# A decoder layer with routed experts on one core: the product in the search for routing weights moves from VectorE to POOL

## The chip, the cores and the metric

The kernel runs on one core of a Trainium2 chip. The time is device microseconds of that core for one execution. The core's engines are named as in the profile: PE multiplies matrices, DVE and ACT and POOL work on rows of 128 partitions, SP only issues transfers. POOL also issues indirect transfers: an instruction `DMA_INDIRECT` takes row addresses from SBUF and sends 128 rows to 128 places in HBM.

## The reference, cut to what matters

A decoder layer for 64 sequences of 64 tokens (4096 tokens of width 256): self-attention, cross-attention with 16 heads, and a mixture of 64 experts of which each token takes 8. The last part is the one that the change touches:

```python
logits = x @ gate_w.T
topv, topi = jax.lax.top_k(logits, TOP_K)            # 8 of 64 experts
rw = softmax(topv)                                   # the routing weights
gate, up = split(einsum('nh,eih->nei', x, gu_w))
inter_w = silu(gate) * up * W[:, :, None]            # W: rw spread over 64 experts, 0 elsewhere
out = einsum('nei,ehi->nh', inter_w, dp_w) + shared expert
```

## The kernel before, in words

The program has three stages. The attention stage takes 32 tiles of 128 tokens; for each tile it finds the 8 experts of a token, gives each pair of token and expert a slot in a buffer in HBM that is sorted by expert, and copies the token's row into its 8 slots (POOL, 8 `DMA_INDIRECT` a tile, L573).

The expert stage, which the change touches, runs 176 steps of two blocks of 128 slots: 160 sparse steps (two blocks of slots of the routed experts) and 16 shared steps (two blocks of plain tokens for the shared expert, two at the start and one behind every 11 sparse steps, 14 in all). A variable s numbers all steps and n the sparse ones alone. The engines go through the steps as a pipeline. In PE's turn s it turns the rows of step s (L1664), multiplies with the gate and up weights of step s-1 (L1682), turns the result of step s-2 (L1690) and projects step s-3 into `bank_y` (L1701, L1703). DVE in its turn s matches the rows of step s with their tokens (`match_row` L1814, `name_row` L1822), makes the product of step s-1 (`gate_inner` L1840), copies the projection of step s-3 into a ring of results `y` (`copy_y` L1849, for shared steps L1854) and makes the target rows of step s (`bound_row` L1832). POOL sends the two blocks of a sparse step's result to the rows of `expert_out_scratch` (`scatter`, two `DMA_INDIRECT` at L1623). A scatter of step s waits until `y` holds the step, its targets are there, and PE has projected step s+1 (`y_ready` of s+2).

Two rings couple DVE to POOL. The ring `y` has HELD = 8 places: `copy_y(s)` waits until the scatter (or store) of the result that held the place has landed. The ring of targets has 8 places: `bound_row` of sparse step n waits until the scatter of sparse step n-8 has landed.

In the same stage DVE finds the weight of each of a token's 8 slots, for a later use (`find_weights`). For each of 32 tiles it compares the 64 expert slots of a token with its 8 sorted slots (128x512, L1871), multiplies by the 64 weights (128x512, L1876), and sums over the 64 (L1881). One of these three instructions stands at the end of each DVE turn from sparse step 24 on, so that a tile takes three sparse steps and the search ends with step 119. SP loads the slots and weights (`metas`) in four parts behind steps 4, 16, 60 and 88.

The last stage loads the 8 results of each token from `expert_out_scratch`, which needs every scatter landed, weighs and sums them, normalises and stores.

Of the kernel before, what the change touches and what calls it, by code (L numbers as in the profile page):

```python
# [11 lines left out]
ALU = mybir.AluOpType  # L12
ACT = mybir.ActivationFunctionType
AX = mybir.AxisListType

P = 128
# [3 lines left out]
TILES = N // P  # L20
# [3 lines left out]
EXPERTS, INNER, TOP_K = 64, 64, 8  # L24
# [16 lines left out]
SPARSE_STEPS = (N * TOP_K // P + EXPERTS) // 2  # L41
STEPS = SHARED_STEPS + SPARSE_STEPS
# [1368 lines left out]
x_in0 x_in1 x_in2 x_in3 x_in4 x_in5 x_in6 x_in7  # L1411
x_turned x_copied gate_up_done silu_done gated inner_turned inner_copied y_ready y_copied
row_matched row_named row_bounded
y_stored0 y_stored1 y_stored2 y_stored3 y_stored4 y_stored5 y_stored6 y_stored7
y_scattered0 y_scattered1 y_scattered2 y_scattered3 y_scattered4 y_scattered5 y_scattered6 y_scattered7
slots_as_float w_matched w_kept w_summed
""".split()

# [1 line left out]
def expert_phase(nc, sig, end, out, slot_d, row_d, meta_d, y_d, shared_d, place_d, first_d, bound_d, count, jump, w8, gu, dp,  # L1420
                 places, rows, slot_of, weights, scattered, down):

    with ExitStack() as stack:
        def sb(name, shape, dt=F32):
            return stack.enter_context(nc.sbuf_tensor(name, shape, dt))
# [20 lines left out]
        silu = [sb(f"silu{n}", [P, 2, INNER]) for n in range(2)]  # L1446
        inter = [sb(f"inter{n}", [P, 2, INNER]) for n in range(2)]
        inter_t = [sb(f"inter_t{n}", [P, P]) for n in range(2)]
        HELD = 8
        y = [sb(f"y{n}", [P, 2, D]) for n in range(HELD)]  # L1450

        beyond = sb("outside", [P, 2 * SPARSE_STEPS], U32)
# [7 lines left out]
        slots = sb("slots", [P, TILES, TOP_K], U32)  # L1460
        slots_f = slots[:, :, :].bitcast(F32)
        metas = sb("metas", [P, TILES // 2, 2 * EXPERTS])
        shared_kept = sb("shared_kept", [P, 2 * KEPT, D])
        w_match = sb("w_match", [P, TOP_K, EXPERTS])

        def bank(name, n):
            return stack.enter_context(nc.psum_tensor(name, [P, n, 512], F32))
# [7 lines left out]
        for n in range(SPARSE_STEPS):  # L1475
            order.append(("sparse", n))
            if n % 11 == 10 and n // 11 < later:
                order.append(("shared", SHARED_FIRST + n // 11))
        META_STEPS, META_TILES = (4, 16, 60, 88), TILES // 4
        steps_of = {step: s for s, step in enumerate(order)}  # L1480

        def sparse(s):
            return order[s][0] == "sparse"

        def number(s):
            return order[s][1]
# [4 lines left out]
        def y_free(s):  # L1491

            while s >= 0 and stays(s):
                s -= HELD
            if s < 0:
# [106 lines left out]
        @block.gpsimd  # L1602
        def _(pool):
            nc.gpsimd.memset(identity[:, :], 0.0).then_inc(sig["identity_zeroed3"], 1)
            pool.wait_ge(sig["identity_zeroed3"], 1)
            nc.gpsimd.affine_select(out=identity[:, :], in_=identity[:, :], compare_op=ALU.not_equal, fill=1.0,
                                    base=0, pattern=[[-1, P]], channel_multiplier=1).then_inc(sig["identity_made3"], 1)
            nc.gpsimd.memset(minus_half[:, :], -0.5).then_inc(end["constants4"], 1)

            def fill(out, pattern, base, step):  # L1610
                nc.gpsimd.iota(out, pattern, base=base, channel_multiplier=step,
                               allow_small_or_imprecise_dtypes=True).then_inc(sig["numbered"], 1)

            fill(part[:, :], [[0, 1]], 0, 1)
            fill(column[:, :], [[1, TOP_K]], 0, 0)

            def scatter(s):
                n = number(s)
                pool.wait_ge(sig["y_copied"], s + 1)
                pool.wait_ge(sig["row_bounded"], n + 1)  # L1620
                pool.wait_ge(sig["y_ready"], min(s + 2, STEPS))
                for j in range(2):
                    nc.gpsimd.indirect_dma_start(  # L1623
                        out=y_d[:, :],
                        out_offset=bass.IndirectOffsetOnAxis(ap=target[n % 8][:, j:j + 1], axis=0),
                        in_=y[s % HELD][:, j, :], in_offset=None, bounds_check=N * COLS - 1, oob_is_err=False)\
                        .then_inc(sig[f"y_scattered{s % HELD}"], 16)

            for s in range(STEPS):
                if sparse(s):  # L1630
                    scatter(s)
            for n in range(HELD):
                pool.wait_ge(sig[f"y_scattered{n}"], 32 * sum(sparse(s) for s in range(n, STEPS, HELD)))

            def root(t):
                pool.wait_ge(end["var"], t + 1)
                nc.gpsimd.tensor_tensor(rs[:, t % 4:t % 4 + 1], ve[:, t % 4:t % 4 + 1], minus_half[:, :], ALU.pow)\
                    .then_inc(end["rstd"], 1)

            pool.wait_ge(end["constants4"], 1)  # L1640
            for t in range(TILES):
                root(t)
# [146 lines left out]
        def _(dve):  # L1789
# [66 lines left out]
                                                          ALU.mult, ALU.add)  # L1856
                last.then_inc(sig["y_copied"], 1)

            def find_weights(n):

                t, stage = n // 3, n % 3
                if n % (3 * META_TILES) == 0:
                    part_of = n // (3 * META_TILES)
                    dve.wait_ge(sig["metas_in"], 16 * (part_of + 1))
                    dve.wait_ge(sig["slots_in"], 16 * (part_of + 1))
                    own = slice(t, t + META_TILES)
                    nc.vector.tensor_copy(slots_f[:, own, :], slots[:, own, :]).then_inc(sig["slots_as_float"], 1)
                    dve.wait_ge(sig["slots_as_float"], part_of + 1)
                wide = [P, TOP_K, EXPERTS]
                if stage == 0:  # L1870
                    nc.vector.tensor_tensor(w_match[:, :, :], metas[:, t % (2 * META_TILES), 0:EXPERTS].unsqueeze(1).to_broadcast(wide),  # L1871
                                            slots_f[:, t, :].unsqueeze(2).to_broadcast(wide), ALU.is_equal)\
                        .then_inc(sig["w_matched"], 1)
                elif stage == 1:
                    dve.wait_ge(sig["w_matched"], t + 1)
                    nc.vector.tensor_tensor(w_match[:, :, :], w_match[:, :, :],  # L1876
                                            metas[:, t % (2 * META_TILES), EXPERTS:].unsqueeze(1).to_broadcast(wide), ALU.mult)\
                        .then_inc(sig["w_kept"], 1)
                else:
                    dve.wait_ge(sig["w_kept"], t + 1)  # L1880
                    nc.vector.tensor_reduce(w8[:, t, :], w_match[:, :, :], AX.X, ALU.add).then_inc(sig["w_summed"], 1)  # L1881

            for s in range(STEPS + 3):
                now = s < STEPS and sparse(s)
                if now and number(s) == 0:
                    table_slots()
                if now:
                    match_row(s)
                if 0 <= s - 1 < STEPS:
                    gate_inner(s - 1)  # L1890
                if now:
                    name_row(s)
                if 0 <= s - 3 < STEPS:
                    copy_y(s - 3)
                if now:
                    bound_row(s)
                n = number(s) - 24 if now else None
                if now and 0 <= n < 3 * TILES:
                    find_weights(n)

            def chain(t, k):
                if k == 0:
# [85 lines left out]
```

## Time and profile before

The kernel takes 1561.42 us (median of 3 runs, 1560.5 to 1565.2). The profiled execution took 1559.32 us, its span is 1557.6 us.

| engine | busy us in the span | share | instructions |
|---|---|---|---|
| PE matmul | 1409.1 | 90% | 9324 |
| DVE | 1147.6 | 74% | 3731 |
| ACT | 781.7 | 50% | 2649 |
| POOL | 1001.0 | 64% | 991 |

The shares are means over three stages with different limits. For the change only the expert stage counts, which lies between about 1015 and 1455 us of the span. In it a busy share of an engine has to be read together with the gaps between its instructions: the profile counts neither issuing nor waiting as busy, so an engine at 77% may have no free time at all. What ended a gap stands in brackets at the end of a timeline row; "issue" means that nothing in the profile was waited for.

### The profile page before, as it was taken

Reading aid. Unit: us, or ns where it says so; the run is one execution under the profiler, and the core shown is the slowest. Engines: PE = TensorE matmul, PEld = TensorE weight load, DVE = VectorE, ACT = ScalarE, POOL = GpSimd, SP = SyncE. Lnnn points to the kernel's source line nnn. Section 1 sums busy time; section 2 is a strip of 40 time slices with the busy share of each in tenths; the row PEclk is TensorE's granted clock in tenths of the full one; section 3 lists DMA queues with packets and bytes.
Section 4 is the critical chain, followed back from the end, with each engine's and each line's share of the span. In section 5 each row is a group of like instructions: output and inputs, shape, how many; then the busy total and the mean of one; then the engine's idle time right before and its main releaser. Section 6 shows DMA issues by size and latency. Waiting matters only on the chain. (4 is left out here: it accounts for less than half of the span.)

```text
span 1557.6 us, 35026 instructions
## 1 busy us (share of the span) xinstructions
PE 1409.1 (90%) x9324; PEld 1157.4 (74%) x9324; DVE 1147.6 (74%) x3731; ACT 781.7 (50%) x2649; POOL 1001.0 (64%) x991
## 2 busy tenths in 40 slices
PE   3789999999999999999999998389999999999587
PEld 2678888888888888888888887267777767776354
DVE  2477887878878878878888785545888787665488
ACT  3456556565565645564655644034444444444354
POOL 3427777777777767677777765437777777777322
PEclk7699999999999989999999998589999999999799
DMA  8332332332323312212222128677888877885897
GB/s 285 110 128 77 103 116 79 107 103 98 118 76 103 111 51 77 75 54 81 68 66 83 51 68 202 261 205 242 243 253 255 244 242 230 254 246 161 316 421 305
DMA packets 184341, 247.99 MB, mean 159 GB/s; under 512 B 30796, under 2 KB 160921, under 8 KB 179748
## 3 DMA queue, kind: packets, MB, share of 16 engines
q1 hardware_dynamic: 150820, 171.55, 35.3%
q0 software_dynamic: 27648, 69.28, 12.0%
q10 hardware_dynamic: 5760, 5.87, 1.1%
q8 instruction: 45, 0.74, 0.2%
q14 instruction: 68, 0.56, 0.1%
HBM read 136.98 MB, written 117.98 MB: 164 GB/s over the span
## 5 line engine op out<-in xcount | busy, mean ns | idle before, releaser
L573 POOL DMA_INDIRECT slot_scratch<-xrow x256 | 273.7, 1069 | 197.7 <-DVE xrow L1225 73.4
L1623 POOL DMA_INDIRECT expert_out_scratch<-y,targets x320 | 319.2, 998 | 119.3 <-issue 69.7
L860 ACT ACTIVATE q_work<-q_work 128x128 f32<-128x128 f32 x512 | 151.2, 299 | 132.1 <-DVE q_work L1058 132.1
L1682 PE MATMUL bank_g<-gu,x_turned 128*128 (+1 forms) x1408 | 193.9, 281 | 6.1 <-issue 2.8
L1741 ACT ACTIVATE x_turned<-bank_x 128x512 f32<-128x512 f32 x176 | 105.1, 597 | 184.5 <-PE bank_x L1664 171.3
L764 PE MATMUL bank_d<-wo_w,o2t 128*128 128x256 f32 x1536 | 194.8, 287 | 3.0 <-DVE o2t L977 3.0
L764 PEld LDWEIGHTS bank_d<-wo_w,o2t 128*128 128x128 f32 x1536 | 189.1, 194 | 3.1 <-DVE o2t L977 3.1
L1682 PEld LDWEIGHTS bank_g<-gu,x_turned 128*128 128x128 f32 x1408 | 172.8, 193 | 16.6 <-issue 15.0
L522 POOL TENSOR_TENSOR q_rs<-q_ve,minus_half 128x8 f32<-128x8 f32 x64 | 105.6, 1650 | 91.2 <-DVE q_ve L1048 90.7
L628 PE MATMUL bank_c<-wq_w,x1t 128*128 128x512 f32 x576 | 145.6, 398 | 3.3 <-DVE x1t L977 2.8
L1664 PE MATMUL bank_x<-identity,x_rows 128*128 128x128 f32 x704 | 116.9, 290 | 25.6 <-DMA x_rows<-token_row_scratch 25.6
L1664 PEld LDWEIGHTS bank_x<-identity,x_rows 128*128 128x128 f32 x704 | 75.5, 143 | 83.2 <-issue 79.7
L729 PE MATMUL bank_c<-k2t,stage_b 128*128 128x64 f32 x1024 | 130.4, 290 | 0.0
L628 PEld LDWEIGHTS bank_c<-wq_w,x1t 128*128 128x128 f32 x576 | 108.7, 193 | 25.7 <-DVE x1t L977 3.2
L1701 PE MATMUL bank_y<-dp,inter_t 64*128 (+1 forms) x352 | 123.0, 429 | 5.0 <-ACT inter_t L1756 2.5
L729 PEld LDWEIGHTS bank_c<-k2t,stage_b 128*128 128x128 f32 x1024 | 126.7, 205 | 0.6 <-issue 0.3
L1703 PE MATMUL bank_y<-dp,inter_t 64*128 64x256 f32 x352 | 123.0, 430 | 0.0
L1849 DVE COPY y<-bank_y 128x512 f32<-128x512 f32 x160 | 110.6, 691 | 14.8 <-PE bank_y L1703 5.2
L1840 DVE TENSOR_TENSOR inter<-silu,bank_g 128x128 f32<-128x128 f32 x176 | 50.5, 287 | 88.4 <-ACT silu L1748 82.5
L860 ACT ACTIVATION_READ_ACCUMULATOR q_work<-q_work 128x1 f32 x512 | 97.0, 190 | 0.0
L977 DVE TENSOR_TENSOR o2t<-bank_d,o2t 128x512 fp32r<-128x512 f32 x128 | 81.9, 682 | 10.6 <-ACT o2t L848 10.6
L1748 ACT ACTIVATE silu<-bank_g 128x128 f32<-128x128 f32 x176 | 48.9, 278 | 71.9 <-PE bank_g L1682 70.1
(253 smaller groups left out, 3189.4 us busy)
## 6 DMA issues: line engine op xcount, KB each, us to landing
x_rows<-slot_scratch SPq DMA_DIRECT2D x320, 136.0 KB
results<-expert_out_scratch SPq DMA_DIRECT2D x32, 1024.0 KB, 8.8
slot_scratch<-zeros SPq DMA_DIRECT2D x16, 816.0 KB, 4.5
dp<-in_down SPq DMA_DIRECT2D x161, 64.0 KB
slot_scratch<-zeros SPq DMA_DIRECT2D x8, 1088.0 KB, 7.7
gu<-in_gate_up SPq DMA_DIRECT2D x11, 768.0 KB, 9.5
expert_out_scratch<-y,targets POOLq DMA_INDIRECT x320
token_row_scratch<-xrow SPq DMA_DIRECT2D x32, 136.0 KB, 1.8
```

What stands on the lines that cost most here:

```text
L522: nc.gpsimd.tensor_tensor(out_, base, minus_half[:, 0:width], ALU.pow).then_inc(sig[done], 1)
L573: nc.gpsimd.indirect_dma_start(out=slot_d[:, :], out_offset=bass.IndirectOffsetOnAxis(ap=xrow[slot][:, SLOT8 + k:SLOT8 + k + 1].bitcast(U3 ...
L628: last = nc.tensor.matmul(target, left[a][:, c, :], right(b, c), start=(n == 0 and c == 0), stop=(n == len(PASSES) - 1 and c == C - 1))
L729: last = nc.tensor.matmul(bank_c[:, n, p * S:(p + 1) * S], q2t[:, n, 2 * p:2 * p + 2, :].rearrange("p h s -> p (h s)"), k2t[:, p // 2, n * ...
L764: last = nc.tensor.matmul(bank_d[:, 0, 0:D], o2t[a][:, h, :], wo_w[b][:, h, :], start=(n == 0 and h == 0), stop=(n == len(PASSES) - 1 and ...
L860: last = nc.scalar.activation(q2s[:, h, :], q2[:, h, :], ACT.Square, accum_out=q2_ss[:, h:h + 1])
L1623: nc.gpsimd.indirect_dma_start(out=y_d[:, :], out_offset=bass.IndirectOffsetOnAxis(ap=target[n % 8][:, j:j + 1], axis=0), in_=y[s % HELD][ ...
L1664: mm = nc.tensor.transpose(bank_x[:, s % 2, (2 * j + c) * P:(2 * j + c + 1) * P], x_in[s % 8][:, j, c * P:(c + 1) * P], identity[:, :])
L1682: mm = nc.tensor.matmul(bank_g[:, s % 2, j * P:(j + 1) * P], xt[s % 2][:, j, c, :], w, start=(c == 0), stop=(c == C - 1))
L1701: nc.tensor.matmul(bank_y[:, 0, 0:D], inter_t[s % 2][0:INNER, :], dp[0:INNER, bass.ds(own, D)], start=True, stop=True)
L1703: nc.tensor.matmul(bank_y[:, 1, 0:D], inter_t[s % 2][INNER:P, :], dp[INNER:P, ring * D:(ring + 1) * D], start=True, stop=True).then_inc(si ...
L1849: nc.vector.tensor_copy(y[s % HELD][:, :, :], bank_y[:, :, 0:D])\
```

## The change

The product of the weight search leaves DVE. POOL makes it, in four pieces of 2x64 = 128 columns for each tile, one piece behind each pair of scatters of the sparse steps 24 to 151. DVE keeps the comparison and the sum; both now stand in every fourth sparse step, the sum of a tile in sparse step 32 + 4t, which is eight sparse steps behind its comparison, and the comparison of the tile two further on directly behind it. The buffer of the search, `w_match`, is doubled, and the ring `y` gets 7 places instead of 8. The third and fourth loads of `metas` stand behind steps 76 and 110 instead of 60 and 88. The sum waits for the fourth piece of its tile; the comparison waits for the sum of the tile two before.

```diff
-        HELD = 8
+        HELD = 7
-        w_match = sb("w_match", [P, TOP_K, EXPERTS])
+        w_match = [sb(f"w_match{n}", [P, TOP_K, EXPERTS]) for n in range(2)]
-        META_STEPS, META_TILES = (4, 16, 60, 88), TILES // 4
+        META_STEPS, META_TILES = (4, 16, 76, 110), TILES // 4
+        WEIGHED_FROM, SUMMED_LATER = 24, 8
...
-            for s in range(STEPS):
-                if sparse(s):
-                    scatter(s)
+            def keep_weights(t, piece):
+                own = slice(piece * TOP_K // 4, (piece + 1) * TOP_K // 4)
+                home = w_match[t % 2]
+                meta = metas[:, t % (2 * META_TILES), EXPERTS:].unsqueeze(1).to_broadcast([P, TOP_K // 4, EXPERTS])
+                pool.wait_ge(sig["w_matched"], t + 1)
+                nc.gpsimd.tensor_tensor(home[:, own, :], home[:, own, :], meta, ALU.mult).then_inc(sig["w_kept"], 1)
+
+            for n in range(SPARSE_STEPS):
+                scatter(steps_of["sparse", n])
+                m = n - WEIGHED_FROM
+                if 0 <= m < 4 * TILES:
+                    keep_weights(m // 4, m % 4)
...
+            def match_weights(t):
+                if t % META_TILES == 0:
+                    float_slots(t // META_TILES)
+                dve.wait_ge(sig["slots_as_float"], t // META_TILES + 1)
+                if t >= 2:
+                    dve.wait_ge(sig["w_summed"], t - 1)
...
-                elif stage == 1:
-                    dve.wait_ge(sig["w_matched"], t + 1)
-                    nc.vector.tensor_tensor(w_match[:, :, :], w_match[:, :, :],
-                                            metas[:, t % (2 * META_TILES), EXPERTS:].unsqueeze(1).to_broadcast(wide), ALU.mult)\
-                        .then_inc(sig["w_kept"], 1)
...
+            def sum_weights(t):
+                dve.wait_ge(sig["w_kept"], 4 * t + 4)
+                nc.vector.tensor_reduce(w8[:, t, :], w_match[t % 2][:, :, :], AX.X, ALU.add).then_inc(sig["w_summed"], 1)
...
-                n = number(s) - 24 if now else None
-                if now and 0 <= n < 3 * TILES:
-                    find_weights(n)
+                m = number(s) - WEIGHED_FROM if now else -1
+                if m >= SUMMED_LATER and m % 4 == 0 and (m - SUMMED_LATER) // 4 < TILES:
+                    sum_weights((m - SUMMED_LATER) // 4)
+                if m >= 0 and m % 4 == 0 and m // 4 < TILES:
+                    match_weights(m // 4)
```

On POOL, around sparse step 24, before the change (two scatters a row; y0, y2 and so on are places of the ring):

```order
L1623 DMA expert_out_scratch<-y2,targets 32768x256 x2
L1623 DMA expert_out_scratch<-y3,targets 32768x256 x2
L1623 DMA expert_out_scratch<-y4,targets 32768x256 x2
L1623 DMA expert_out_scratch<-y5,targets 32768x256 x2
L1623 DMA expert_out_scratch<-y6,targets 32768x256 x2
```

And the same place with the change:

```order
L1624 DMA expert_out_scratch<-y6,targets 32768x256 x2
L1624 DMA expert_out_scratch<-y0,targets 32768x256 x2
L1635 TENSOR_TENSOR w_match0<-w_match0,metas 128x128
L1624 DMA expert_out_scratch<-y1,targets 32768x256 x2
L1635 TENSOR_TENSOR w_match0<-w_match0,metas 128x128
L1624 DMA expert_out_scratch<-y2,targets 32768x256 x2
L1635 TENSOR_TENSOR w_match0<-w_match0,metas 128x128
L1624 DMA expert_out_scratch<-y3,targets 32768x256 x2
L1635 TENSOR_TENSOR w_match0<-w_match0,metas 128x128
```

Nothing was taken out of POOL's queue; from here on each pair of scatters but the last eight has a product of 128 columns behind it, 128 of them in all.

On DVE, the turns of sparse steps 24 and 25 before the change (the comparison of tile 0 ends the first, its product the second):

```order
L1832 SCALAR_TENSOR_TENSOR targets<-named0,outside 128x2
L1867 CAST slots<-slots 128x64
L1871 TENSOR_TENSOR w_match<-metas,slots 128x512
L1814 SCALAR_TENSOR_TENSOR match1,matched1<-x_rows5,slot_of,column 128x8 x2
L1840 TENSOR_TENSOR inter0<-silu0,bank_g 128x128
L1822 TENSOR_TENSOR named1<-matched1,x_rows5 128x2
L1849 COPY y2<-bank_y 128x512
L1832 SCALAR_TENSOR_TENSOR targets<-named1,outside 128x2
L1876 TENSOR_TENSOR w_match<-w_match,metas 128x512
```

And the end of the turn of sparse step 32 with the change, where DVE sums tile 0 and compares tile 2:

```order
L1824 SCALAR_TENSOR_TENSOR match0,matched0<-x_rows4,slot_of,column 128x8 x2
L1850 TENSOR_TENSOR inter1<-silu1,bank_g 128x128
L1832 TENSOR_TENSOR named0<-matched0,x_rows4 128x2
L1859 COPY y5<-bank_y 128x512
L1842 SCALAR_TENSOR_TENSOR targets<-named0,outside 128x2
L1888 TENSOR_REDUCE w8<-w_match0 128x8
L1882 TENSOR_TENSOR w_match0<-metas,slots 128x512
```

The 32 products of 128x512 are gone from DVE, and the sum, which came right behind DVE's own product, now stands behind a wait for POOL, with the comparison and all later turns queued behind it.

## Rows read from the trace of the kernel before

**Rows 1.** Busy us (instructions) of PE, PEld, DVE, ACT, POOL by stretch; clock, DMA share, GB/s

```profile
1100.00:1150.00 50.00, 49.91 (x376) 38.15 (x374) 42.67 (x188) 23.05 (x66) 38.49 (x38) 1.00 0.84 254
1350.00:1400.00 50.00, 49.36 (x370) 37.58 (x368) 30.24 (x163) 22.60 (x65) 38.12 (x40) 1.00 0.83 250
1400.00:1450.00 50.00, 38.82 (x281) 28.30 (x281) 24.60 (x124) 16.81 (x50) 38.12 (x40) 0.93 0.63 189
```

**Rows 2.** Groups of POOL's scatters: busy us, mean ns, then idle us before them

```profile
L1623 POOL DMA_INDIRECT expert_out_scratch<-y,targets x320 | 319.2, 998 | 119.3 <-issue 69.7 <-DVE targets L1832 31.7 <-PE bank_y L1703 13.7
```

**Rows 3.** Timeline of POOL: start us, us; in brackets the idle before

```profile
1034.29 0.99 POOL L1623 DMA_INDIRECT expert_out_scratch<-y,targets  x1 [18.75 <-DVE targets L1832]
...
1453.09 0.98 POOL L1623 DMA_INDIRECT expert_out_scratch<-y,targets  x1 [0.30 <-issue]
```

**Rows 4.** Chain that ended last, behind the last scatter: start us, us, what

```profile
1453.09 2.09 DMA expert_out_scratch<-y,targets
1455.26 4.74 DMA results<-expert_out_scratch
```

**Rows 5.** Timeline of PE, the turning of two successive steps

```profile
1204.85 0.66 PE L1664 MATMUL bank_x<-identity,x_rows 128*128 128x128 f32 x4
1207.11 0.66 PE L1664 MATMUL bank_x<-identity,x_rows 128*128 128x128 f32 x4
```

**Rows 6.** Groups of POOL's products and other instructions by shape

```profile
L548 POOL TENSOR_TENSOR q_work<-q_work,q_rs 128x1024 f32<-128x1024 f32 x32 | 60.8, 1899 | 2.5
L554 POOL TENSOR_TENSOR k2s<-k,k_rs 128x512 f32<-128x512 f32 x32 | 33.3, 1041 | 2.5
L537 POOL TENSOR_TENSOR x_n<-x_g,beta_b 128x256 f32<-128x256 f32 x32 | 23.3, 727 | 2.5
L515 POOL TENSOR_TENSOR wkv_w<-stage_b,wkv_w 128x2048 fp32r<-128x2048 f32 x1 | 4.5, 4525 | 10.9 <-ACT wkv_w L848 10.9
L1606 POOL TENSOR_SCALAR_AFFINE_SELECT identity<-identity 128x128 f32<-128x128 f32 x1 | 0.3, 294 | 0.1
```

**Rows 7.** Timeline of POOL in the attention stage, sums between scatters

```profile
787.38 0.97 POOL L573 DMA_INDIRECT slot_scratch<-xrow  x1 [0.30 <-issue]
788.37 1.31 POOL L562 TENSOR_TENSOR v<-v_new,bkv_b 128x512 f32<-128x512 f32 x1
790.04 0.99 POOL L573 DMA_INDIRECT slot_scratch<-xrow  x1 [0.36 <-issue]
...
816.53 1.31 POOL L562 TENSOR_TENSOR v<-v_new,bkv_b 128x512 f32<-128x512 f32 x1
818.13 0.99 POOL L573 DMA_INDIRECT slot_scratch<-xrow  x1 [0.29 <-issue]
```

**Rows 8.** Timelines of DVE and POOL, the first and the last long scatter

```profile
1089.78 0.69 DVE L1871 TENSOR_TENSOR w_match<-metas,slots 128x512 f32<-128x512 f32 x1
1090.03 1.29 POOL L1623 DMA_INDIRECT expert_out_scratch<-y,targets  x1 [0.30 <-issue]
...
1330.17 1.25 POOL L1623 DMA_INDIRECT expert_out_scratch<-y,targets  x1 [0.30 <-DVE targets L1832]
```

**Rows 9.** Groups of DVE's instructions in the search and the targets

```profile
L1814 DVE SCALAR_TENSOR_TENSOR match<-x_rows,slot_of,column 128x8 f32<-128x8 uint32 x320 | 59.3, 222 | 0.3 <-issue 0.3
L1832 DVE SCALAR_TENSOR_TENSOR targets<-named,outside 128x2 uint32<-128x2 uint32 x160 | 25.0, 157 | 25.6 <-DMA expert_out_scratch<-y,targets 23.2 <-issue 2.1
L1876 DVE TENSOR_TENSOR w_match<-w_match,metas 128x512 f32<-128x512 f32 x32 | 22.0, 687 | 0.0
L1871 DVE TENSOR_TENSOR w_match<-metas,slots 128x512 f32<-128x512 f32 x32 | 21.9, 685 | 0.1
```

**Rows 10.** Timeline of DVE around its longest wait for a landing

```profile
1300.68 0.68 DVE L1849 COPY y<-bank_y 128x512 f32<-128x512 f32 x1
1304.48 0.16 DVE L1832 SCALAR_TENSOR_TENSOR targets<-named,outside 128x2 uint32<-128x2 uint32 x1 [3.13 <-DMA expert_out_scratch<-y,targets]
```

**Rows 11.** The same columns in the five us behind that wait

```profile
1305.00:1310.00 5.00, 3.69 (x16) 2.86 (x17) 4.00 (x19) 0.88 (x2) 3.85 (x4) 0.66 0.59 174
```

More of the change, by code:

```diff
@@ L1413 @@
 row_matched row_named row_bounded
-y_stored0 y_stored1 y_stored2 y_stored3 y_stored4 y_stored5 y_stored6 y_stored7
-y_scattered0 y_scattered1 y_scattered2 y_scattered3 y_scattered4 y_scattered5 y_scattered6 y_scattered7
+y_stored0 y_stored1 y_stored2 y_stored3 y_stored4 y_stored5 y_stored6
+y_scattered0 y_scattered1 y_scattered2 y_scattered3 y_scattered4 y_scattered5 y_scattered6
 slots_as_float w_matched w_kept w_summed
@@ L1857, in copy_y @@
                 last.then_inc(sig["y_copied"], 1)
[L1859 to L1868, printed above, removed]
-                wide = [P, TOP_K, EXPERTS]
[L1870 to L1873, printed above, removed]
-                elif stage == 1:
-                    dve.wait_ge(sig["w_matched"], t + 1)
-                    nc.vector.tensor_tensor(w_match[:, :, :], w_match[:, :, :],
-                                            metas[:, t % (2 * META_TILES), EXPERTS:].unsqueeze(1).to_broadcast(wide), ALU.mult)\
-                        .then_inc(sig["w_kept"], 1)
-                else:
-                    dve.wait_ge(sig["w_kept"], t + 1)
-                    nc.vector.tensor_reduce(w8[:, t, :], w_match[:, :, :], AX.X, ALU.add).then_inc(sig["w_summed"], 1)
@@ new lines, in float_slots @@
+            def float_slots(part_of):
+                dve.wait_ge(sig["metas_in"], 16 * (part_of + 1))
+                dve.wait_ge(sig["slots_in"], 16 * (part_of + 1))
+                own = slice(part_of * META_TILES, (part_of + 1) * META_TILES)
+                nc.vector.tensor_copy(slots_f[:, own, :], slots[:, own, :]).then_inc(sig["slots_as_float"], 1)
+            def match_weights(t):
[4 more added lines that the diff above has]
+                    dve.wait_ge(sig["w_summed"], t - 1)
+                wide = [P, TOP_K, EXPERTS]
+                nc.vector.tensor_tensor(w_match[t % 2][:, :, :],
+                                        metas[:, t % (2 * META_TILES), 0:EXPERTS].unsqueeze(1).to_broadcast(wide),
+                                        slots_f[:, t, :].unsqueeze(2).to_broadcast(wide), ALU.is_equal)                    .then_inc(sig["w_matched"], 1)
```

## The prediction

> **What bounds the kernel now.** I read first the busy time of the engines in stretches of the expert stage, then POOL's own group and timeline, then the chain of waits at the stage's end.
>
> In the stretches PE looks like the bound: 49.9 of 50 us from 1100 us on and 49.4 from 1350 us on [rows 1]. POOL stands at 38.5 and 38.1 us, which looks like room for 11 us. It is none. POOL's time is the same in three stretches that differ in everything else: in the first DVE runs the search (42.7 us busy), in the second the search is over (30.2 us), in the third PE has run out of work and is down to 38.8 us; POOL does 38 to 40 scatters in each. What paces it lies in POOL itself: behind each scatter of 0.97 us stands a gap of 0.30 us in which it waited for nothing [rows 3]. The sum over the stage says it exactly. From the first scatter at 1034.29 us to the end of the last at 1454.07 us are 419.8 us [rows 3]. The 320 scatters are busy for 319.2 us and idle for 119.3 us, of which 18.75 us lie before the first [rows 2, 3]: 100.5 us within the stage, and 319 gaps of 0.30 us are 95.7 us of that. Real waiting on POOL is 4.8 us in 420. POOL works without a pause, and the last stage waits for it: the chain goes from the last scatter's landing at 1455.2 us to the load of the results [rows 4].
>
> PE is near, but it isn't the bound. A step takes it 2.26 us from one turning to the next [rows 5]; with 176 steps for 160 sparse ones that is 2.49 us for each pair of scatters, against 419.8/160 = 2.62 us on POOL.
>
> **The change part by part.** *Pieces on POOL*: 128 products of 128 columns, one behind each pair of scatters (the order of POOL's queue, shown with the change). The trace has none of this shape, so I go by POOL's two-input instructions of other widths [rows 6]. A line through 256 columns (727 ns) and 2048 (4525 ns) rises by 2.12 ns a column and gives 456 ns at 128. A line through the two products with a broadcast operand, 512 (1041 ns) and 1024 columns (1899 ns), gives 1041 - 384 x 1.68 = 397 ns. Bounds: 294 ns, the 128x128 select with one input, and 727 ns, twice the columns. The new product reads two rows of distinct numbers as the first pair does, so I take 456 ns: 128 x 0.456 = 58.4 us.
>
> *Gaps*: in the attention stage sums stand between scatters. A sum starts 0.02 us after the scatter before it ends, and the scatter behind it starts 0.36 or 0.29 us after the sum ends [rows 7]. So the 0.30 us gap stays in front of the scatter and the piece is laid beside it: (0.36 + 0.29)/2 + 0.02 - 0.30 = 0.045 us more, 128 x 0.045 = 5.8 us; bounds 0 and 10.
>
> The GPSIMD Engine Reference of the Trainium skill (section Performance versus the Vector engine) gives 4497 ns for a two-input addition of 2048 columns, with some 2.6 cycles of 1.2 GHz a column. Worked out from these figures, as an estimate, 128 columns cost 4497 - 1920 x 2.6/1.2 = 337 ns, and the pieces 43 us instead of 58; the row of 4525 ns agrees with the page's 2048 columns, the row of 727 ns lies far above its slope.
>
> *The product leaves DVE*: 32 x 0.687 us = 22 us [rows 9]. This lies beside POOL's work, and DVE isn't late: it waits itself, 23.2 us, for landings of scatters. It buys nothing directly. One thing it does give: where DVE's 128x512 comparison or product is under way as a scatter starts, the scatter takes longer, 1.29 us at 1090.03 us with the comparison begun 0.25 us earlier. There are 24 scatters above 1.05 us, the first and the last of them in [rows 8], all behind these two instructions; the mean of 998 ns against 973 makes it 320 x 0.025 = 8 us in all [rows 2]. One of two such instructions goes and the comparison stays: half of it, -4 us; bounds 0 and -8.
>
> *Collisions of the pieces*: if POOL's pieces wait for DVE's instructions as these scatters do, and for all of them that read two operands from SBUF (per sparse step two at L1814 and two of 0.16 us, and a quarter of a comparison, [rows 9]), a piece meets one in three cases out of ten and waits half its length: some 0.044 us, 5.6 us in all. The rows show no such wait behind the short ones, so between 0 and 5.6; I take 2.
>
> SBUF — State Buffer of the Trainium skill (section SBUF: two separate sides) states such a rule: DVE with two inputs from SBUF and a GpSimd instruction that reads SBUF share a port pair, held by one of them for its whole instruction while the other is blocked. The long scatters agree (1.29 against 0.97 us); by it the 5.6 us would be due in full, and the sum 3.6 us higher.
>
> *The sum waits for POOL*: DVE's turn of sparse step n now stops until POOL is through with step n-5. Behind it are queued the comparison, then the next turn's `match_row`, `gate_inner` and `copy_y`, and PE waits for `gate_inner`. Does POOL itself run dry then? When it releases DVE, two more sparse steps are ready for it (`y` and `y_ready` of n-4 and n-3 need nothing of the stopped DVE): 2 x (2.56 + 0.50) = 6.1 us of work. Before its next copy is made DVE needs the sum (as long as the product), the comparison (0.69 us each), two matches of 0.22 us and the copy of 0.68 us [rows 9, 10], with the two short ones about 3.2 us, and PE for the projection behind it at most a turn of 2.26 us: 5.5 us. So POOL goes on. The trace has a stop of this kind: DVE waited 3.13 us for a landing until 1304.48 us, PE's granted clock fell from full (2.4 GHz) to half (1.2 GHz) behind it, 0.66 as the mean of the next five us, and POOL was busy 3.85 us of these five [rows 10, 11], as much as ever. Cost 0; the cover gone, it is the second rival.
>
> *Ring of 7, later loads*: in DVE's turn s the copy, which is three steps behind, waits for the scatter of step s-10 (before: s-11), the targets in the same turn for that of eight sparse steps back; the targets stay the tighter wait. The third load of `metas` is wanted at sparse step 88, the fourth at 120, both more than ten steps behind their issue. Cost 0.
>
> *Sum*: 58.4 + 5.8 - 4 + 2 = 62.2 us on POOL's unbroken line. Own execution: 1559.32 + 62 = 1621.5 us. The median of the runs lies 2.1 us above that execution: 1561.4 + 62 = 1623.6, said as 1623 us.
>
> What is late next is still POOL: 4 x (2.62 + 0.49) = 12.4 us a tile, against 4 x 2.49 = 10 us of PE.
>
> **Rivals.** *A: the pieces go into the gaps.* If the 0.30 us before a scatter is sequencer time that a piece can lie beside, a piece costs 0.456 - 0.30 = 0.16 us (20 us in all) and at 294 ns or less nothing; with the longer scatters gone (-4 to -8) the kernel would then be faster, 1555 us. It decides from a piece of some 0.33 us downward. For it: nothing in the profile is waited for in the gap. Against it: a sum in just this place left a gap of 0.29 and 0.36 us behind it [rows 7]. Faster 0.02; the part way (about 1580) falls outside the range too, 0.03.
>
> *B: POOL runs dry behind each stop.* DVE stops in each of the 32 tiles, PE idles, its clock falls to half as in [rows 11], and the projection that POOL needs comes late. In [rows 11] PE lost 5 x (1 - 0.66) = 1.7 us by the clock: 32 x 1.7 = 54 us at most, of which POOL's 6.1 us of ready work cover a part, so 1636 to 1677 us, 1650 if half of it is covered. For it: the clock fell after a stop of 3.13 us, and 12.4 - 10 us a tile make stops of 2.4 us the rule. Against it: POOL showed nothing of it then. 0.13.
>
> *C: the pieces are cheaper than the line through two distinct operands says*, between the select's 294 ns and the broadcast line's 397 ns, with no new gap and no collisions: 37.6 to 50.8 us of pieces, less 4, so 1595 to 1608 us, most likely the upper end, where the nearer rows are. For it: the new product has a broadcast operand too. Against it: that operand repeats a row, not one number. 0.22. (By the page's 337 ns it would be 1600 us.)
>
> **How the numbers follow.** Forecast 0.60, C 0.22, B 0.13, A and its part way 0.05. The forecast's own range is 1612 to 1636 us. The range of 8 in 10 reaches into C below and into B above: 1604 to 1648 us. No case but A brings a time at or under that of before; 0.3% (5 us), about what a measurement of this kernel tells from none, is far from the others: faster 0.02, same 0.02, slower 0.96.
>
> **What would show it.** Right: POOL's new group of 128 products at 0.40 to 0.50 us; scatters still 0.97 us with 0.30 us gaps, one more gap of that size behind each piece; POOL's line from first to last scatter at about 482 us with a few us of real waiting; PE's busy share in the stage down to eight or nine tenths; DVE's wait for landings nearly gone and a new one of 60 to 80 us in front of the sum, ended by POOL's piece; fewer long scatters. Wrong: gaps in front of scatters behind pieces far under 0.30 us (A), waits of POOL for `y` or PE of a us or more in every fourth step (B), or pieces above 0.6 us.

## The result, and the profile after

The changed kernel takes 1604.8 us (median of 10 runs, 1593.2 to 1608.6) against 1561.6 us (10 runs, 1557.7 to 1565.2): a ratio of 1.0267, interval 1.0242 to 1.0293. That is 42 to 43 us more, where the forecast said 62: by the ratio 1603.1 us on the 1561.4 that the forecast started from, just under the low end of its wide range (1604) and well under the forecast's own 1612 to 1636. The sign and the engine were right, the size wasn't.

The page's shares first (busy us, share, instructions), which alone would mislead here too:

```profile
PE 1430.6 (89%) x9324; PEld 1168.9 (73%) x9324; DVE 1147.2 (71%) x3699; ACT 783.9 (49%) x2649; POOL 1060.1 (66%) x1119
```

POOL is at 66%, and it is still the bound. Two stretches of the expert stage in the columns of [rows 1]:

```profile
1100.00:1150.00 50.00, 45.65 (x310) 33.77 (x306) 31.18 (x143) 19.29 (x55) 40.71 (x49) 0.93 0.71 214
1400.00:1450.00 50.00, 44.67 (x313) 33.39 (x314) 34.16 (x150) 19.17 (x55) 41.77 (x52) 0.97 0.70 210
```

PE, busy for 49.9 us of the first stretch before, is down to 45.7, and at 1400 us, where it had run out of work, it still has some. POOL does 40.7 and 41.8 us against 38.1 to 38.5. PE now goes at POOL's pace.

POOL's two groups (busy us, mean ns, idle us before them), which answer to [rows 2]:

```profile
L1624 POOL DMA_INDIRECT expert_out_scratch<-y,targets x320 | 316.8, 990 | 102.7 <-issue 63.8 <-DVE targets L1842 29.9 <-PE bank_y L1713 6.4
L1635 POOL TENSOR_TENSOR w_match<-w_match,metas 128x128 f32<-128x128 f32 x128 | 61.6, 481 | 1.9
```

And POOL's timeline, with the first and last scatter and, between them, a piece with the scatters around it, to be read against [rows 3]:

```profile
1039.00 1.00 POOL L1624 DMA_INDIRECT expert_out_scratch<-y,targets  x1 [18.45 <-DVE targets L1842]
...
1200.85 0.98 POOL L1624 DMA_INDIRECT expert_out_scratch<-y,targets  x1 [0.30 <-issue]
1201.84 0.49 POOL L1635 TENSOR_TENSOR w_match<-w_match,metas 128x128 f32<-128x128 f32 x1
1202.49 1.02 POOL L1624 DMA_INDIRECT expert_out_scratch<-y,targets  x1 [0.17 <-issue]
...
1502.53 0.98 POOL L1624 DMA_INDIRECT expert_out_scratch<-y,targets  x1 [0.30 <-issue]
```

From the start of the first scatter to the end of the last are now 464.5 us; before they were 419.8: 44.7 more, where the forecast had 482 us. (The two profiled executions differ by 48.0; the other 3.3 us lie outside this line. Its first scatter starts 4.7 us later, behind an attention stage whose code is the same, and that start lies anywhere between 1027.6 and 1039.3 us in the traces of this case. Below, POOL's line is therefore compared, and totals only as medians.)

What is in the 44.7 us: the pieces, 61.6 us. The scatters, 2.4 us less. The pauses, 86.1 us in all instead of 100.6: 14.5 us less, although there are 128 instructions more to pause for. The timeline shows why. In front of a scatter that follows a scatter POOL still pauses for 0.30 us; in front of one that follows a piece it pauses for 0.17 us, in 126 of 128 cases. A piece shortens the pause behind it by 0.13 us, where the forecast had it lengthen that pause a little.

DVE's groups in the search and around it (columns as in [rows 9]):

```profile
L1882 DVE TENSOR_TENSOR w_match<-metas,slots 128x512 f32<-128x512 f32 x32 | 22.7, 708 | 3.0
L1888 DVE TENSOR_REDUCE w<-w_match 128x8 f32<-128x512 f32 x32 | 21.9, 684 | 38.9 <-POOL w_match L1635 38.9
L1842 DVE SCALAR_TENSOR_TENSOR targets<-named,outside 128x2 uint32<-128x2 uint32 x160 | 26.9, 168 | 0.0
L1832 DVE TENSOR_TENSOR named<-matched,x_rows 128x2 uint32<-128x2 f32 x160 | 33.2, 207 | 0.0
L1824 DVE SCALAR_TENSOR_TENSOR match<-x_rows,slot_of,column 128x8 f32<-128x8 uint32 x320 | 69.6, 254 | 0.0
L1850 DVE TENSOR_TENSOR inter<-silu,bank_g 128x128 f32<-128x128 f32 x176 | 50.2, 285 | 113.2 <-ACT silu L1758 109.7 <-issue 3.3
```

One of its stops in front of the sum, in DVE's timeline, and the comparison behind it:

```profile
1199.41 0.69 DVE L1888 TENSOR_REDUCE w<-w_match 128x8 f32<-128x512 f32 x1 [1.80 <-POOL w_match L1635]
1200.20 0.69 DVE L1882 TENSOR_TENSOR w_match<-metas,slots 128x512 f32<-128x512 f32 x1
```

DVE's wait for landings (23.2 us, [rows 9]) is gone, and a new wait of 38.9 us for POOL's pieces stands before the sum, as the forecast described it, if smaller than its 60 to 80 us. It costs POOL next to nothing: POOL's waits beyond its usual pauses add up to 4.8 us over the stage, where they were 3.6 us before (counted from the medians, 0.304 us before; 0.305 us, and 0.165 us behind a piece, with the change).

The stage's end is the same chain as [rows 4], 49 us later (start us, us, what):

```profile
1502.53 2.09 DMA expert_out_scratch<-y,targets
1504.62 0.02 SPq L1590
1504.64 0.04 issue
1504.68 4.64 DMA results<-expert_out_scratch
```

### The profile page after: what moved, and what is told of

It reads as the page before. It is cut to its first block and busy times, and to the rows that moved or that the text cites. A ratio compares the mean times of both kernels' runs of the same rounds, so it can differ in the third digit from the quotient of the medians.

```text
span 1605.6 us, 35152 instructions
## 1 busy us (share of the span) xinstructions
PE 1430.6 (89%) x9324; PEld 1168.9 (73%) x9324; DVE 1147.2 (71%) x3699; ACT 783.9 (49%) x2649; POOL 1060.1 (66%) x1119
## 5 line engine op out<-in xcount | busy, mean ns | idle before, releaser
L1692 PE MATMUL bank_g<-gu,x_turned 128*128 (+1 forms) x1408 | 200.0, 287 | 8.3 <-issue 5.7
L1692 PEld LDWEIGHTS bank_g<-gu,x_turned 128*128 128x128 f32 x1408 | 177.1, 197 | 22.3 <-issue 20.2
```

Source lines behind the costliest of these rows:

```text
L1692: mm = nc.tensor.matmul(bank_g[:, s % 2, j * P:(j + 1) * P], xt[s % 2][:, j, c, :], w, start=(c == 0), stop=(c == C - 1))
```

## The experiments

The theory at the start: the whole loss is the pieces' time on POOL's unbroken line, each at its 0.48 us less 0.13 us that the pause behind it gives back. The rivals: the loss comes by the couplings (the smaller ring, the later loads, the sum that waits), or the pauses were misread. Each ratio below is to the kernel before as it ran beside that experiment (medians of 1559.1 to 1560.3 us).

**The change without its pieces.** POOL's products are left out; ring, loads, double buffer and the new places of sum and comparison stay.

```diff
-                if 0 <= m < 4 * TILES:
-                    keep_weights(m // 4, m % 4)
...
-                dve.wait_ge(sig["w_kept"], 4 * t + 4)
+                dve.wait_ge(sig["w_matched"], t + 1)
```

> The changed kernel without POOL's 128 products (the routing weights are not multiplied in; the sum waits for DVE's comparison instead). Theory: all of the cost is POOL's own line, so it falls back to the line of before or a few us under it, since only one of two long DVE instructions is left to lengthen scatters: 412 to 420 us from the first scatter to the last, 1553 to 1562 us in all. Rival: the wait of the sum for POOL, the ring of 7 or the later loads cost something by themselves: above 1566 us.

Measured: 1556.5 us, ratio 0.9981 (0.9963 to 0.9998). The group of its scatters:

```profile
L1624 POOL DMA_INDIRECT expert_out_scratch<-y,targets x320 | 314.8, 984 | 121.5 <-issue 69.2 <-DVE targets L1840 28.4 <-PE bank_y L1711 14.9
```

And the first and last of them in POOL's timeline:

```profile
1036.07 0.99 POOL L1624 DMA_INDIRECT expert_out_scratch<-y,targets  x1 [18.68 <-DVE targets L1840]
...
1452.78 0.97 POOL L1624 DMA_INDIRECT expert_out_scratch<-y,targets  x1 [0.31 <-issue]
```

The line is 417.7 us, 2.1 less than before; scatters average 984 ns instead of 998, and one of the two DVE instructions behind which they grew long is gone (10 above 1.05 us instead of 24). That is as expected: all of the loss is the pieces.

**The smaller ring alone**, in the kernel before:

```diff
-        HELD = 8
+        HELD = 7
```

> The kernel before with a ring of 7 results instead of 8 and nothing else. Theory: the ring of 8 targets is the tighter wait, so nothing changes: 417 to 421 us from the first scatter to the last, the time of before within 0.2%. Rival: DVE's copies now wait for landings, and POOL loses a us here and there: 422 us or more.

Measured: 1559.5 us, ratio 1.0004 (0.9981 to 1.0027), a line of 419.5 us (before 419.8). The ring costs nothing.

**Each piece twice.** A second product of the same operands, into a tile that is not used in this stage, stands ahead of each piece.

```diff
+                pool.wait_ge(sig["w_aside"], 4 * t + piece)
+                aside = xrow[0][:, 0:2 * EXPERTS].rearrange("p (k e) -> p k e", k=2)
+                nc.gpsimd.tensor_tensor(aside, home[:, own, :], meta, ALU.mult).then_inc(sig["w_aside"], 1)
```

> Each piece twice: POOL makes the product once into a tile that nothing reads and then as in the changed kernel. Theory: the first product behind a scatter gets back 0.13 us of the 0.30 us gap, the second gets nothing back, so 128 second products cost 0.48 to 0.50 us each, 61 to 64 us more than the changed kernel (the first 128 cost 44): 1664 to 1670 us. Rival: a product costs some 0.35 us wherever it stands, and the line was shortened by something else: about 45 us more, 1650 us.

Measured: 1650.6 us, ratio 1.060 (1.056 to 1.0641); the line is 513.8 us, 49.3 more than with single pieces. POOL's timeline:

```profile
1205.38 0.47 POOL L1637 TENSOR_TENSOR xrow<-w_match,metas 128x128 f32<-128x128 f32 x1
1205.80 0.46 POOL L1638 TENSOR_TENSOR w_match<-w_match,metas 128x128 f32<-128x128 f32 x1
1206.42 1.01 POOL L1624 DMA_INDIRECT expert_out_scratch<-y,targets  x1 [0.17 <-issue]
```

The first product on a pair costs 44.7/128 = 0.35 us, the second 49.3/128 = 0.385. The pause of 0.17 us is there once, so the second gives nothing back there; but two products in a row overlap by 0.06 us in the records (the mean over 128), and each is a little shorter (476 and 469 ns). The theory's rise of 61 us or more was too high; 49.3 us lies near the rival's 45, and the time is the rival's 1650. That the 0.13 us is given back once for each group of products rests on the rows, which show one short pause for two products, and not on this time.

**Half as many pieces of twice the width**, one behind every second pair:

```diff
-                own = slice(piece * TOP_K // 4, (piece + 1) * TOP_K // 4)
+                own = slice(piece * TOP_K // 2, (piece + 1) * TOP_K // 2)
...
-                if 0 <= m < 4 * TILES:
-                    keep_weights(m // 4, m % 4)
+                if 0 <= m < 4 * TILES and m % 2:
+                    keep_weights(m // 4, m % 4 // 2)
```

> 64 pieces of 256 columns, one behind every second pair of scatters, in place of 128 pieces of 128. Theory: each costs 0.73 us + 0.02 - 0.13, 40 us in all, so 38 to 41 us over the kernel before: 1597 to 1602 us, with gaps of 0.17 us behind a piece. Rival: the gap behind a product grows with its length (0.17 us behind 0.48 us, about 0.3 behind 1.31 us in the attention stage): 0.2 us or more behind 0.73 us, 1601 to 1608 us.

**One piece of 512 columns for each tile**, behind every fourth pair:

```diff
-                own = slice(piece * TOP_K // 4, (piece + 1) * TOP_K // 4)
+                own = slice(0, TOP_K)
...
-                if 0 <= m < 4 * TILES:
-                    keep_weights(m // 4, m % 4)
+                if 0 <= m < 4 * TILES and m % 4 == 3:
+                    keep_weights(m // 4, 0)
```

> The changed kernel with one product of 512 columns on POOL for each tile (behind every fourth pair of scatters) instead of four of 128. Theory: behind a product the pause of POOL is 0.17 us whatever the product's length, so each costs its duration, about 1.3 us, plus 0.02, less the 0.13 us by which the pause is shorter: 32 x 1.2 = 38 us, POOL's line from first to last scatter 456 to 458 us. Rival: the pause behind a product as long as the attention stage's sum (1.31 us) is again 0.29 to 0.36 us; then 32 x 1.33 = 43 us and a line of 461 us or more.

Measured: halves 1595.0 us, ratio 1.0232 (1.02 to 1.0264), a line of 456.1 us; wholes 1594.6 us in a single run, a line of 456.0 us. The wholes meet their theory. The halves are a little cheaper than theirs (36.3 us on the line instead of 38 to 41): no scatter is above 1.05 us there, and the scatters' 5.6 us less were not in it. POOL's timeline with the halves:

```profile
1210.21 0.75 POOL L1635 TENSOR_TENSOR w_match<-w_match,metas 128x256 f32<-128x256 f32 x1
1211.13 1.01 POOL L1624 DMA_INDIRECT expert_out_scratch<-y,targets  x1 [0.17 <-PE bank_y L1713]
```

And with the wholes:

```profile
1213.74 1.28 POOL L1635 TENSOR_TENSOR w_match<-w_match,metas 128x512 f32<-128x512 f32 x1
1215.19 1.01 POOL L1624 DMA_INDIRECT expert_out_scratch<-y,targets  x1 [0.17 <-issue]
```

The pause is 0.17 us behind a product of 0.48, 0.75 and 1.28 us, so its length doesn't set it. The third is as long as the sums of the attention stage, behind which [rows 7] show 0.36 and 0.29 us: what made those longer isn't the length of the product before them. The groups of the products, of the halves and then of the wholes:

```profile
L1635 POOL TENSOR_TENSOR w_match<-w_match,metas 128x256 f32<-128x256 f32 x64 | 48.0, 749 | 0.7
```

```profile
L1635 POOL TENSOR_TENSOR w_match<-w_match,metas 128x512 f32<-128x512 f32 x32 | 41.3, 1290 | 0.4
```

Wider pieces cost less in all (61.6, 48.0 and 41.3 us) and give back less often. Between halves and wholes the 6.7 us of cheaper products meet 32 x 0.13 = 4.2 us less given back, 1.7 us more of real waits on POOL and 0.9 us of longer scatters.

**The shortest product**: the kernel without pieces, with a fill of one column behind each pair.

```diff
+                    pool.wait_ge(sig["w_kept"], m)
+                    nc.gpsimd.memset(aside[:, :], 0.0).then_inc(sig["w_kept"], 1)
```

> As the kernel without pieces (the routing weights are not multiplied in), but with a fill of one column, about 0.1 us, behind each of the same 128 pairs of scatters. Theory: 0.02 + 0.10 + 0.17 us fit into the 0.30 us that stand between two scatters anyway, so it takes the time of the kernel without pieces within 2 us. Rival: the gap in front of a scatter stays 0.30 us behind so short an instruction, and the 0.13 us are only hidden by a longer one: 128 x 0.12 = 15 us more.

Measured: 1554.1 us, ratio 0.9978 (0.9961 to 0.9995), a line of 415.4 us (417.7 without the fills).

```profile
1205.06 0.97 POOL L1625 DMA_INDIRECT expert_out_scratch<-y,targets  x1 [0.30 <-issue]
1206.01 0.14 POOL L1643 MEMSET aside<- 128x1 f32 x1
1206.34 0.97 POOL L1625 DMA_INDIRECT expert_out_scratch<-y,targets  x1 [0.19 <-DVE targets L1844]
1207.62 0.97 POOL L1625 DMA_INDIRECT expert_out_scratch<-y,targets  x1 [0.31 <-issue]
```

The fill begins 0.02 us before the scatter's record ends, so 0.14 + 0.19 us leave 0.31 us from scatter to scatter, the usual pause: 128 instructions of 0.13 us cost nothing. Some 0.13 us of a pause between scatters can hold other work of POOL; the products, which are longer, got no more than that back.

**What made the attention stage's pauses longer.** The first idea was an instruction of the sequencer: there a wait of its own, for DVE's masked scores, stands between the sum and the scatter. So such a wait, with the count-up that belongs to it, was put ahead of each scatter behind a piece. (What it waits for is a count of 1, which was reached long before.)

```diff
+                m = n - 1 - WEIGHED_FROM
+                if 0 <= m < 4 * TILES:
+                    wait_alone(pool, sig["w_matched"], pool.snap(reached, min_val=1, max_val=1), sig["w_held"])
```

> The changed kernel with one more wait and count-up in POOL's sequencer ahead of the scatters behind a piece; the wait's count stands in a register, as in the loop of the attention stage, and has long been reached. Theory: in the attention stage it is this kind of instruction, not the sum in front, that makes the gap 0.28 to 0.36 us, so the gap behind a piece grows from 0.17 to 0.28 to 0.36 us: 14 to 24 us more from the first scatter to the last than the 464.5 us of the changed kernel. Rival: the gap there comes from the longer sum or from its data; then it stays 0.17 us and the line 464 to 466 us.

Measured: 1605.0 us, ratio 1.0278 (1.0248 to 1.0309), a line of 468.9 us, and the pause stayed what it was:

```profile
1207.03 0.47 POOL L1638 TENSOR_TENSOR w_match<-w_match,metas 128x128 f32<-128x128 f32 x1
1207.66 1.01 POOL L1627 DMA_INDIRECT expert_out_scratch<-y,targets  x1 [0.17 <-issue]
```

The idea fell: the line is 4.4 us longer than the changed kernel's in a few real waits, not in the pauses, so one wait more, for something long done, costs nothing here. Next the attention stage's own wait was taken out of the changed kernel:

```diff
-                at(d, scores_masked)
```

> The changed kernel without the extra constant wait for the masked scores that POOL has in the attention step between a sum and the scatter behind it. Theory: this extra instruction is what lengthens the pause behind the attention stage's sums to 0.28 to 0.36 us; without it they show 0.16 to 0.18 us. Rival: the pause comes from something else in that stage (its scatters' operands, the engine's other work), and most stay at 0.28 us or more. Either way the time stays within 0.3% of the changed kernel's and the 128 pauses behind the pieces stay at 0.17 us.

Measured: 1605.9 us in a single run, within 0.1% of the changed kernel. The pauses behind all 30 sums that a scatter follows are 0.16 or 0.17 us now:

```profile
819.68 1.31 POOL L562 TENSOR_TENSOR v<-v_new,bkv_b 128x512 f32<-128x512 f32 x1
821.16 0.99 POOL L573 DMA_INDIRECT slot_scratch<-xrow  x1 [0.17 <-issue]
```

With the run before it, this says that what counts is not the instruction but the event that it waits for. The trace of the kernel before confirms it, in rows that the forecast did not use. DVE's masks (two instructions, one row where they adjoin) around four such sums, and the scatters not shown above:

```profile
525.69 0.68 DVE L1073 TENSOR_TENSOR stage_b<-bank_c,mask_t 128x512 f32<-128x512 f32 x1
529.02 1.80 POOL L573 DMA_INDIRECT slot_scratch<-xrow  x1 [0.16 <-issue]
...
560.18 0.69 DVE L1073 TENSOR_TENSOR stage_b<-bank_c,mask_t 128x512 f32<-128x512 f32 x1 [1.48 <-PE bank_c L729]
561.76 0.99 POOL L573 DMA_INDIRECT slot_scratch<-xrow  x1 [1.95 <-DVE stage_b L1073]
...
787.87 1.29 DVE L1073 TENSOR_TENSOR stage_b<-bank_c,mask_t 128x512 f32<-128x512 f32 x2
815.97 1.28 DVE L1073 TENSOR_TENSOR stage_b<-bank_c,mask_t 128x512 f32<-128x512 f32 x2
```

In [rows 7] the scatters start at 790.04 and 818.13 us; the masks end at 789.16 and 817.25: 0.88 us in both. At 561.76 us, where the wait is plain (1.95 us) and the profile names it, the mask ended 0.89 us before. So it goes in 27 of the 30 tiles, 0.87 to 0.89 us, whenever the sum ended. In three tiles the mask was over 1.06 us or more before the scatter, and only there is the pause 0.16 or 0.17 us (529.02 us is one: the mask ended at 526.37). The pause of 0.26 to 0.36 us that was labelled "issue" in 25 tiles was a wait for DVE, whose event came before the sum's end but took 0.88 us to set the scatter going.

**The other way to lengthen nothing.** In the kernel before, the search was set behind a mark that POOL makes in each step, so that DVE's long instructions fall between scatters:

```diff
+                    m = number(s) - MARKS_FROM
+                    if 0 <= m < 96:
+                        if m:
+                            pool.wait_ge(sig["marked"], m)
+                        nc.gpsimd.memset(mark[:, :], 0.0).then_inc(sig["marked"], 1)
...
+                k = number(s) - 25 if now else -1
+                if 0 <= k < 3 * TILES:
+                    dve.wait_ge(sig["marked"], number(s) - 5 - MARKS_FROM + 1)
                 if now:
                     match_row(s)
+                if 0 <= k < 3 * TILES:
+                    find_weights(k)
...
-                n = number(s) - 24 if now else None
-                if now and 0 <= n < 3 * TILES:
-                    find_weights(n)
```

> The kernel before, with DVE's three search instructions a tile kept on DVE but moved behind the next step's match_row, which waits until POOL is through with the scatters of five steps earlier; POOL marks this with a fill of one column behind 96 pairs of scatters. Theory: the fills are free, and a long DVE instruction now begins in the middle of a scatter and ends before the next one starts, so no scatter is lengthened: 412 to 415 us from the first to the last, 0.3 to 0.5% under the kernel before. Rival: a stop of DVE in every step leaves PE late and POOL waits for results: above 420 us, slower than before.

Measured: 1601.3 us, ratio 1.0255 (1.023 to 1.028), a line of 456.8 us. The groups of POOL's scatters and of DVE's matches, and then a scatter of POOL's timeline:

```profile
L1625 POOL DMA_INDIRECT expert_out_scratch<-y,targets x320 | 313.1, 978 | 150.9 <-issue 71.7 <-PE bank_y L1710 47.7 <-DVE targets L1839 27.2
L1821 DVE SCALAR_TENSOR_TENSOR match<-x_rows,slot_of,column 128x8 f32<-128x8 uint32 x320 | 60.4, 226 | 85.4 <-POOL mark L1638 85.4
```

```profile
1207.49 0.97 POOL L1625 DMA_INDIRECT expert_out_scratch<-y,targets  x1 [1.15 <-PE bank_y L1710]
```

The scatters did get shorter, by 6 us in all, and POOL ran dry: it waits 47.7 us for PE's projection and DVE waits 85.4 us for POOL; between them PE waits for DVE's product `inter` (8.4 us, its weight loads 12.1 us). The theory missed and its rival came true. This is the starving that the forecast's second rival describes, but without its falling clock: PE's granted clock is 1.00 from 1100 to 1150 us. A wait in each step starves POOL; the change's own wait, in one step of four and with two steps in hand, does not.

**A search without long instructions.** In the kernel before, POOL is left alone, and DVE compares, multiplies and sums in one instruction of 128x64 for each slot, eight for a tile, two at the end of each sparse step from 24 to 151. The loads of `metas` stand as late as in the changed kernel.

```diff
+                for k in (k0, k0 + 1):
+                    last = nc.vector.scalar_tensor_tensor(w_match[:, k, :], metas[:, home, 0:EXPERTS], slots_f[:, t, k:k + 1],
+                                                          metas[:, home, EXPERTS:], ALU.is_equal, ALU.mult,
+                                                          accum_out=w8[:, t, k:k + 1])
```

> The kernel before, with the search fused on DVE and POOL left alone: eight instructions of 128x64 for each tile that compare, multiply and sum in one go, two in each sparse step from the 24th on, in place of a comparison, a product and a sum of 128x512. Theory: no two-input instruction of DVE is long enough any more to lengthen a scatter by 0.3 us; the 24 scatters above 1.05 us go, POOL's line falls from 419.8 to 412 to 415 us, and the kernel is 0.3 to 0.5% faster than before. Rival: the many short instructions each lengthen a scatter a little, or DVE's added time makes POOL wait; POOL's line stays at 418 us or more, and the kernel is the same or slower.

Measured: 1554.5 us (11 runs), ratio 0.9967 (0.9948 to 0.9986). The groups of POOL's scatters and of DVE's new instruction:

```profile
L1623 POOL DMA_INDIRECT expert_out_scratch<-y,targets x320 | 311.7, 974 | 120.3 <-issue 69.2 <-DVE targets L1832 31.3 <-PE bank_y L1703 14.3
L1872 DVE SCALAR_TENSOR_TENSOR w_match<-metas,slots 128x64 f32<-128x64 f32 x256 | 62.6, 281 | 0.1
```

No scatter is above 1.05 us, their mean is 974 ns, and the line is 413.1 us, 6.7 less than before; the scatters alone give 7.5. This is faster than both kernels, if by little against the one before (0.1 to 0.5%), although DVE works longer for it: 62.6 us and 21 us for reading the sums out, against some 66 us for the three long instructions [rows 9]. DVE had that time; POOL's line is what counts.

## Why the prediction was right in sign and wrong in size

**The bound: right.** POOL's line was the bound before and after, and its growth is the loss: 44.7 us on the line, 43 on the medians, with nothing of it left when the pieces are left out.

**The pieces: right.** Forecast 456 ns and 2 us in all for collisions, 60.4 us; measured 481 ns, 61.6 us on the line. Their median is 475 ns; if that is the undisturbed length, collisions cost them under 1 us: it was DVE's short instructions that grew instead (last section). The estimate of 337 ns from the GPSIMD Engine Reference of the Trainium skill (section Performance versus the Vector engine) is 30% under the measured 481 ns, by its fixed part: its slope of 2.6 cycles of 1.2 GHz, 2.17 ns a column, agrees with the 2.09 to 2.11 ns between the pieces of 128, 256 and 512 columns.

**The pauses: the step that failed.** Forecast +5.8 us, measured -14.5: a miss of 20.3 us, more than the whole error of the sum (62.2 against 44.7). The forecast took (0.36 + 0.29)/2 us from two sums between scatters [rows 7] and concluded that the 0.30 us pause stays in front of each scatter. But these two pauses weren't the scatter's own; they were waits for DVE's mask. Three other sums of the same trace show the pause itself, 0.16 us. With it the forecast's own sum comes to 58.4 + 128 x (0.16 + 0.02 - 0.30) - 4 + 2 = 41.0 us. Its bounds for this step, 0 to 10 us, left out a gain on the strength of those two rows alone. A pause far under 0.30 us behind a piece was its own first sign of being wrong, and it came.

**The scatters: right in sum, made of two parts.** Forecast -4 us, measured -2.4. The half that was forecast is there without the pieces: 10 long scatters instead of 24, 4 us less. With the pieces one is left, 7 us less. DVE's comparison now stands behind a sum that POOL's piece releases, so it falls on POOL's rhythm: in 24 of 32 tiles it starts 0.66 to 0.69 us after a scatter's start and ends less than 0.1 us after the start of the next one (1200.20 us above, before the scatter at 1200.85). In the six kernels here whose sum waits for POOL, 0 to 4 scatters are long; in the two with the same comparison whose sum does not wait (no pieces, fills alone), 10 are. This gain came by a coupling that the forecast did not have. Against it, a scatter right behind a piece takes 1.01 or 1.02 us instead of 0.97, 128 x 0.04 = 5 us.

**The couplings that it named: right.** Ring, loads and the sum's wait were put at 0. The ring alone and the change without pieces show it for the first two; for the wait it is POOL's 4.8 us of real waiting, 1.2 us more than before.

**The rivals.** *A*, pieces that go into the pauses, was refused for the wrong reason: [rows 7] did not speak against it. It is true to the extent of 0.13 us of each 0.30, and a fill of 0.13 us is free. *B* did not occur here: PE's granted clock did fall (0.93 from 1100 to 1150 us, 1.00 before), but POOL's waits hardly grew. The marked kernel shows such waits at a full clock. *C* gave a time near the measured one, 1595 to 1608 us, but by another mechanism: it rested on pieces of 294 to 397 ns with no change of the pause, and they took 481. A time that fits doesn't confirm the reason.

## What to carry to other kernels

In this kernel, work that was set behind another instruction on a busy engine cost its duration less what it covered of the pause; read that pause in rows where nothing can have been waited for, and from all of them, not from two. "Issue" on a gap says only that no event ended inside it: where a start stands at a constant distance from the end of another engine's instruction, over tiles in which everything else moves, it is a wait, whatever the label. And before moving work off an engine that is not the bound, try to cut it where it is into instructions short enough not to disturb the bound: the fused search, which keeps DVE busy longer, gained 0.3% where the move lost 2.7%.

## What the runs showed of the hardware

- POOL's pause in front of an indirect DMA is 0.30 us behind another one and 0.17 us behind an elementwise product of 0.48 to 1.28 us; behind a fill of 0.13 us it is 0.19 us.
- From the end of a DVE instruction to the start of the scatter that waits for it by a wait of its own, 0.88 us passed, in 27 of 30 tiles.
- Two products in a row on POOL overlap by 0.06 us in the records.
- While POOL's products run, DVE's short instructions with two inputs from SBUF take longer: the name of a row (`named`) 207 ns on average instead of 155, the match of a row 254 instead of 222; without the pieces they take 155 and 223. `inter`, whose second input lies in PSUM, does not (285 against 287). SBUF — State Buffer of the Trainium skill (section SBUF: two separate sides) has a DVE instruction with two inputs from SBUF and a GpSimd instruction that reads SBUF lock each other out of a shared port pair; these rows and the long scatters agree.
- Length matters there: 36 scatters began inside one of the 256 fused instructions of 281 ns and none took above 1.03 us, where the instructions of 0.69 us had 24 above 1.05 us. Why the short ones cost so little stays open.
